# Queries and keys of an attention layer in two 16-bit-float parts instead of three

## The chip, the cores and the metric

The kernel runs on one core of a Trainium2 chip. A core has five engines that run their own instruction streams and meet through semaphores: TensorE (PE, matmul, with its weight loads shown apart as PEld), VectorE (DVE), ScalarE (ACT), GpSimd (POOL) and SyncE (SP, which only issues transfers here). Matmul results land in PSUM, eight banks of 2 KB per partition. The metric is the device time of the whole program in microseconds, lower is better.

## What is computed

Two transformer layers over four sequences of 2048 tokens with 256 features, all inputs and outputs in 32-bit floats. Layer 0 is causal linear attention plus a ternary projection. Layer 1 is the one the change touches: softmax attention with 16 query heads that share 4 key heads of 16 features, plus a mixture of 8 experts. Cut to what matters:

```python
scores = jnp.einsum('bghnd,bhsd->bghns', q, k)      # 16 features per head
attn = jax.nn.softmax(scores / 4.0, axis=-1)        # over 2048 keys
out = jnp.einsum('bghns,bhsd->bghnd', attn, v)
```

with `q = xn @ Wq + bq`, `k = xn @ Wk + bk`, `v = xn @ Wv + bv`.

## The kernel before

Each of the four sequences goes through two stages.

**Tile stage.** Sixteen tiles of 128 tokens. One turn of the loop works on tile i+1 (first projections), tile i (linear attention) and tile i-1 (layer 1's projections and experts). For tile i-1 it also splits the 320 query and key columns of `qkv` into three 16-bit parts whose sum carries nearly all bits of the 32-bit value: ACT writes the first (`high_part`, L608), DVE takes it off (`rest_part`, L876), rounds the rest (`middle_part`, L882) and takes that off (`low_part`, L891). ACT and POOL copy the parts into token-major rows (`qtok`, `qrows`, `ktok`; L615 to L633, L481, L484), PE transposes them (`to_rows`, L1260: 8 blocks for queries, 8 for keys), and ACT copies the transposes into `q1`, `k1` and `k2` (L640, L647). In the gaps PE computes, as "early" blocks, scores of which DVE keeps only the row maxima (L1316 and L939).

**Attention stage.** 16 groups (four blocks of 512 queries, four key heads) of 16 steps; a step is 128 keys against 4 heads of 512 queries. Heads lie in pairs: one at rows 0 to 63 of the array and one at rows 64 to 127, so two matmuls of at most 64 rows run side by side. A pair of heads takes two passes in turn, 64 rows (`k1` with `q1`, L1419) and 34 rows (`k2` with `q2`, L1422), added up in PSUM. The last two of the 34 rows subtract the row maximum. ACT takes the exponential of each pair (L722, 128x1024), and PE multiplies the result by the values in 32-bit floats (`weighted`, L1432, always for the step before). Between them stand the maxima blocks for later queries: 440 per sequence, spread over the first 237 steps (`tiles_of_step`), so 203 steps have two, 34 have one and the last 19 none. A block is two matmuls of 64 rows (L1316), one for each side, and two DVE reductions (L939).

**What sets the order.** All orders are written out by hand, per engine. On PE a step is: first block, two passes for pair 0, two for pair 1, second block if there is one, then `weighted`. The blocks use a ring of three PSUM banks (`M_RING`), one bank per side, so a block's first matmul can only be issued when both its banks are free, and that means that the first side of the block before has been read by DVE:

```python
pe.wait_ge(s["m_read"], m_entry(b, "max", m, 1) + 1)
max_tile(MAXIMA[m], [m_bank(...) for side in range(2)], "m_ps")
```

The scores use two entries of two banks (`S_RING`), so pair p of a step waits for the exponential of pair p of the step before. At keys 6 and 14 of a group PE also transposes new shift rows (`shift_rows`, L1446) and ACT copies them to `q2` (L701); at key 2 the output of the group before is turned (`to_queries`, L1456); once per query block the result is projected (L1479).

**Start.** POOL clears buffers, `qrows` among them (L397), and then builds constants. The ternary weights are worked out by DVE and turned by PE (L1092). The first token statistics (L778) follow when the weights have landed.

## Time and profile before

| | us |
|---|---|
| median of 3 runs | 4087.47 (4085.13 to 4087.48) |
| the profiled execution, own time | 4087.29 |
| its span, first to last instruction | 4085.4 |
| PE busy | 3956.3 (97%) |
| DVE busy | 3377.0 (83%) |
| ACT busy | 2697.7 (66%) |
| POOL busy | 639.2 (16%) |

The span is 1.9 us shorter than the execution's own time. Matmul ends are modelled by the profiler, so PE's 97% includes overlaps of a matmul with the next. The weight-load rows (PEld) show better where PE stood still and for whom. Times in a timeline row are microseconds from the span's start.

### The profile page before, as it was taken

The numbers are of one execution on the slowest core, as the hardware profiler recorded it, in microseconds if no ns is written. First come the engines' busy times: TensorE is split into PE (matmuls) and PEld (weight loads), VectorE is DVE, ScalarE is ACT, GpSimd is POOL, SyncE is SP. The second block draws the span as 40 slices with busy tenths as digits, with TensorE's granted clock in tenths as the row PEclk, the third lists the DMA queues.
The fourth block names the chain that finished last, engine by engine and source line by source line (L and its number), as shares of the span: only waits on it lengthen the run. The fifth ranks groups of instructions, "written<-read, shape, count | busy, mean of one in ns | idle before, by whom it ended". The sixth has DMA issues, their size and how long they took to land.

```text
span 4085.4 us, 78355 instructions
## 1 busy us (share of the span) xinstructions
PE 3956.3 (97%) x31494; PEld 1561.9 (38%) x31494; DVE 3377.0 (83%) x6806; ACT 2697.7 (66%) x3650; POOL 639.2 (16%) x1309
## 2 busy tenths in 40 slices
PE   7999999999899999999989999999998999999999
PEld 4664222222566322222256632222225663222222
DVE  4898999995489899899558989999955898998994
ACT  3446777778344687777834468778773446877777
POOL 4442000000344100000034410000003441000000
PEclk9999999999999999999999999999999999999999
DMA  1000000000000000000000000000000000000000
GB/s 50 14 14 19 1 11 1 11 6 1 15 16 14 17 1 12 5 8 6 1 17 14 14 17 1 11 12 1 6 1 16 14 13 15 1 11 12 1 6 6
DMA packets 43414, 42.56 MB, mean 10 GB/s; under 512 B 8112, under 2 KB 42800, under 8 KB 43056
## 3 DMA queue, kind: packets, MB, share of 16 engines
q1 hardware_dynamic: 43056, 37.57, 2.9%
q8 instruction: 251, 4.11, 0.4%
q14 instruction: 107, 0.88, 0.1%
HBM read 20.78 MB, written 16.78 MB: 9 GB/s over the span
## 4 chain that ended last, share of the span: by engine, by line
PE 91%; DVE 5%; ACT 3%; issue 1%; POOL 0%; SPq 0%; DMA 0%; DVEq 0%; ACTq 0%; POOLq 0%
PE bank L1432 24%; PE bank L1316 15%; PE bank L1419 11%; PE bank L1422 10%; PE bank L1130 3%; PE bank L1305 3%; PE bank L1243 3%; PE bank L1254 3%; PE bank L1236 2%; ACT am L722 2%; PE bank L1170 2%; DVE mx L939 2%; PE bank L1117 2%; PE bank L1193 2%; PE bank L1185 1%; PE bank L1479 1%
## 5 line engine op out<-in xcount | busy, mean ns | idle before, releaser
L939 DVE TENSOR_REDUCE mx<-bank 128x1 f32<-128x512 f32 x4096 | 2572.4, 683 | 149.8 <-PE bank L1316 142.7
L722 ACT ACTIVATE am<-bank 128x1024 f32<-128x1024 f32 x2048 | 1984.9, 1021 | 570.0 <-PE bank L1422 566.1
L1432 PE MATMUL bank<-am,v 128*32 128x512 f32 x8192 | 1091.4, 605 | 2.6 <-ACT am L722 2.6
L1316 PE MATMUL bank<-k,q 64*128 64x512 bf16 (+2 forms) x4224 | 797.7, 380 | 32.3 <-DVE mx L939 20.3
L1419 PE MATMUL bank<-q,k 64*128 64x512 bf16 x4096 | 781.6, 378 | 6.1 <-ACT am L722 1.3
L1422 PE MATMUL bank<-q,k 34*128 34x512 bf16 x4096 | 779.8, 377 | 0.0
L1316 PEld LDWEIGHTS bank<-k,q 64*128 64x128 bf16 x4224 | 199.3, 93 | 1133.7 <-DVE mx L939 991.3
L521 POOL TENSOR_TENSOR qrows<-mmax,minus_one 128x8 bf16<-128x8 f32 x128 | 29.5, 231 | 2413.9 <-DVE mmax L947 2413.9
L1419 PEld LDWEIGHTS bank<-q,k 64*128 64x128 bf16 x4096 | 202.1, 95 | 273.6 <-ACT am L722 138.7
L1422 PEld LDWEIGHTS bank<-q,k 34*128 34x128 bf16 x4096 | 200.9, 95 | 191.5
L1432 PEld LDWEIGHTS bank<-am,v 128*32 128x32 f32 x8192 | 161.8, 108 | 282.2 <-issue 275.7
L557 ACT ACTIVATE phik<-bank 128x256 f32<-128x256 f32 x64 | 24.5, 383 | 261.7 <-PE bank L1130 261.7
L823 DVE TENSOR_TENSOR am<-bank,causal 128x512 f32<-128x512 f32 x256 | 159.0, 684 | 30.6 <-PE bank L1170 30.6
L1045 DVE RECIPROCAL rden<-bank 128x16 f32<-128x16 f32 x64 | 16.5, 258 | 202.4 <-PE bank L1456 200.7
L1130 PE MATMUL bank<-wqkv,xnT 128*128 128x512 f32 x256 | 136.2, 658 | 2.0 <-ACT xnT L542 2.0
L1305 PE MATMUL bank<-woe,am 128*128 128x256 f32 x512 | 130.4, 399 | 0.4
L1243 PE MATMUL bank<-wu,xn2T 128*128 128x512 f32 x256 | 126.6, 617 | 0.0
L1254 PE MATMUL bank<-wve,xn2T 128*128 128x512 f32 x256 | 120.9, 595 | 0.0
L582 ACT ACTIVATE osb<-bank 128x256 f32<-128x256 f32 x64 | 24.5, 383 | 140.4 <-PE bank L1210 140.4
L640 ACT ACTIVATE k<-bank 128x1024 bf16<-128x1024 bf16 x64 | 65.5, 1023 | 64.9 <-PE bank L1260 64.9
L608 ACT ACTIVATE am<-qkv 128x320 bf16<-128x320 f32 x64 | 30.0, 470 | 116.5 <-DVE qkv L858 116.5
L1236 PE MATMUL bank<-w,xn2T 128*128 128x392 f32 x256 | 105.1, 535 | 0.4
(166 smaller groups left out, 3871.1 us busy)
## 6 DMA issues: line engine op xcount, KB each, us to landing
xin<-in_L_attn_x_dram SPq DMA_DIRECT2D x64, 128.0 KB, 2.0
xres_dram<-xn2T SPq DMA_DIRECT2D x64, 128.0 KB, 1.7
yt<-xres_dram SPq DMA_DIRECT2D x16, 512.0 KB, 3.9
out_dram<-yt SPq DMA_DIRECT2D x16, 512.0 KB, 2.9
wqkv<-in_L_attn_W_qkv_dram SPq DMA_DIRECT2D x1, 768.0 KB, 5.5
wu<-in_L_ffn_Wu_dram SPq DMA_DIRECT2D x2, 256.0 KB, 4.9
wve<-in_L_ffn_Wv_dram SPq DMA_DIRECT2D x2, 256.0 KB, 5.2
woe<-in_L_ffn_Wo_dram SPq DMA_DIRECT2D x1, 512.0 KB, 5.2
```

The costliest lines, as they stand in the source:

```text
L722: a.activation(probs[step % PROBS_RING][:, 2 * pair:2 * pair + 2, :], score_banks(entry), ACT.Exp, scale=HD ** -0.5).then_inc(s["s_read"], 1)
L823: v.tensor_tensor(am_rows[j][:, r, :, :, :], bk_(j, r).rearrange("p (c i q) -> p c i q", c=C, i=2), causal[:].unsqueeze(1).unsqueeze(1).br ...
L939: v.reduce_max(mx[pu % MAX_RING][:, side, r:r + rows, column:column + 1] if rows == 1 else mx[pu % MAX_RING][:, side, r:r + rows, column], ...
L1130: last = mm(bk_(j, 2), xnT[j][:, c, :], wqkv[:, c, D:3 * D], start=c == 0, stop=c == C - 1)
L1236: last = mm(bk_(j, 0)[:, 0:QKV1 + E], xn2T[j][:, c, :], w1[:, c, :], start=c == 0, stop=c == C - 1)
L1243: last = mm(bk_(j, 1), xn2T[j][:, c, :], wu[:, c, :], start=c == 0, stop=c == C - 1)
L1254: last = mm(bk_(j, 2), xn2T[j][:, c, :], wve[:, c, :], start=c == 0, stop=c == C - 1)
L1305: last = mm(bk_(j, 2)[:, 0:D], sT[j][:, c, :], woe[:, c, :], start=c == 0, stop=c == ER // P - 1)
L1316: last = mm(banks_of_sides[side][:, i * wide:(i + 1) * wide], q1[half, jj, at:at + P], k1[half, jj // 2, key:key + wide], start=True, stop ...
L1419: mm(score_banks(entry)[:, side, :], k1[half, g, key], q1[half, jj, at], start=True, stop=False)
L1422: last = mm(score_banks(entry)[:, side, :], k2[some, g, key], low[some, :], start=False, stop=True)
L1432: last = mm(banks[HB * h:HB * (h + 1), O_BANK, :], v1[:, kc, grp % KV, :], probs[step % PROBS_RING][:, h, :], start=kc == 0, stop=kc == KC ...
```

## The change

Queries and keys are split into two terms of 16-bit float (`float16`, 11 significant bits) instead of three of `bfloat16` (8 bits). Since `float16` has a small exponent range, a bound on queries and on keys is worked out once at the start from the weights and biases, weights and biases are multiplied by powers of two, and the exponential's scale, an immediate before, is now a 128x1 operand `undo` that takes the powers out again. Per head there are now 48 rows (high, high, low of the query against high, low, high of the key) and two rows for the shift, so the scores of a pair take one pass of 50 rows. The maxima blocks use 48 rows instead of 64.

```diff
-                    for side in range(2):
-                        half = slice(side * HALF, (side + 1) * HALF)
-                        mm(score_banks(entry)[:, side, :], k1[half, g, key], q1[half, jj, at], start=True, stop=False)
-                    for side in range(2):
-                        some = slice(side * HALF, side * HALF + ROWS2)
-                        last = mm(score_banks(entry)[:, side, :], k2[some, g, key], low[some, :], start=False, stop=True)
+                    for side in range(2):
+                        rows = slice(side * HALF, side * HALF + ROWS)
+                        last = mm(score_banks(entry)[:, side, :], k1[rows, g, key], full[rows, :], start=True, stop=True)
...
-                                     scale=HD ** -0.5).then_inc(s["s_read"], 1)
+                                     scale=undo[:]).then_inc(s["s_read"], 1)
...
-            for i in range(2):
-                g.memset(qrows[:, i * TILES // 2:(i + 1) * TILES // 2, :], 0.0).then_inc(s["filled"], 1)
+            for i in range(2):
+                g.memset(qrows[:, i * TILES // 2:(i + 1) * TILES // 2, :, :, :], 0.0).then_inc(s["filled"], 1)
...
+            dve.wait_ge(s["tern_ps"], 1)
+            v.tensor_tensor(squares, w1[:, :, 0:NQK_], w1[:, :, 0:NQK_], ALU.mult).then_inc(s["squares"], 1)
...
+            dve.wait_ge(s["norms_ps"], 1)
+            for i, some in enumerate(parts):
+                v.reduce_max(square_max[:, i:i + 1], bk_(0, 2)[:, some], AX_X).then_inc(s["square_max"], 1)
+            dve.wait_ge(s["root"], 1)
...
+            for i, some in enumerate(parts):
+                v.tensor_scalar(w1[:, :, some], w1[:, :, some], upscale[:, i:i + 1], TOP, ALU.mult, ALU.mult).then_inc(s["scaled"], 1)
...
-                    to_rows(key_rows_bank(t_), [ktok[j][:, i // KV, i % KV, :, :].rearrange("p s d -> p (s d)") for i in range(2 * KV)]
+                    to_rows(key_rows_bank(t_), [ktok[j][:, i, :, :].rearrange("p s d -> p (s d)") for i in range(KV)]
...
-                            half = slice(side * HALF, (side + 1) * HALF)
+                            half = slice(side * HALF, side * HALF + SHIFT)
```

`qrows` holds 2 x 8192 elements per partition instead of 2 x 4592. On ACT the split is now `query_highs` and `key_highs`; on DVE `query_lows`; on POOL one subtraction for the keys' low parts.

TensorE in the attention stage, a step with one maxima block and then one with two. Before (L1316 a maxima block, L1419 and L1422 the two passes of a pair, L1432 `weighted`):

```order
L1316 MATMUL bank<-k,q 128x512 x2
L1419 MATMUL bank<-q,k 128x512 x2
L1422 MATMUL bank<-q_2,k 128x512 x2
L1419 MATMUL bank<-q,k 128x512 x2
L1422 MATMUL bank<-q_3,k 128x512 x2
L1432 MATMUL bank<-am,v 32x512 x4
L1316 MATMUL bank<-k,q 128x512 x2
L1419 MATMUL bank<-q,k 128x512 x2
L1422 MATMUL bank<-q_2,k 128x512 x2
L1419 MATMUL bank<-q,k 128x512 x2
L1422 MATMUL bank<-q_3,k 128x512 x2
L1316 MATMUL bank<-k,q 128x512 x2
```

The same place after (L1335 a maxima block, L1438 the one pass of a pair, L1448 `weighted`):

```order
L1335 MATMUL bank<-k,q 128x512 x2
L1438 MATMUL bank<-q_2,k 128x512 x2
L1438 MATMUL bank<-q_3,k 128x512 x2
L1448 MATMUL bank<-am,v 32x512 x4
L1335 MATMUL bank<-k,q 128x512 x2
L1438 MATMUL bank<-q_2,k 128x512 x2
L1438 MATMUL bank<-q_3,k 128x512 x2
L1335 MATMUL bank<-k,q 128x512 x2
```

Two passes fewer lie between one maxima block and the next thing; the order of the rest is the same.

VectorE at the start of the program, from its last small memset to the first token statistics. Before:

```order
L768 MEMSET spare 128x1
L769 MEMSET spare 128x1
L770 MEMSET spare 128x1
L778 BN_STATS st<-xin 128x6
L780 MEMSET carry_v 128x1
```

After:

```order
L759 MEMSET spare 128x1
L766 TENSOR_TENSOR am<-w 128x640
L767 SCALAR_TENSOR_TENSOR am<-bias_row 128x320
L771 TENSOR_REDUCE bias_max<-am 128x1 x2
L774 TENSOR_REDUCE square_max<-bank 128x1 x2
L777 SCALAR_TENSOR_TENSOR bound<-square_max,bias_max 128x2
L780 TENSOR_SCALAR bound<-bound 128x2
L782 TENSOR_SCALAR spread<-bound 128x2
L784 TENSOR_TENSOR power<-spread,bound 128x2
L786 TENSOR_TENSOR power<-spread,power 128x2
L788 RECIPROCAL upscale<-power 128x2
L789 TENSOR_TENSOR undo<-power 128x1
```

Behind these stand the product for `undo`, four scalings of weights and biases, and only then the first statistics (L803).

## Rows read from the trace of the kernel before

**Rows 1.** The page's part 4, the chain that ended last, by engine.
```profile
PE 91%; DVE 5%; ACT 3%; issue 1%; POOL 0%; SPq 0%; DMA 0%; DVEq 0%; ACTq 0%; POOLq 0%
```

**Rows 2.** Busy by stretch: PE, PEld, DVE, ACT, POOL (x), clock, DMA share, GB/s.
```profile
362.24:1036.00 673.76, 662.66 (x5374) 187.95 (x5370) 573.34 (x962) 521.18 (x558) 20.39 (x91) 1.00 0.02 7
```

**Rows 3.** Timeline of one step with two blocks: start, duration, work, [idle before <-releaser].
```profile
638.16 0.39 PE L1316 MATMUL bank<-k,q 64*128 64x512 bf16 x2
...
638.38 0.38 PE L1419 MATMUL bank<-q,k 64*128 64x512 bf16 x2
...
639.08 1.94 ACT L722 ACTIVATE am<-bank 128x1024 f32<-128x1024 f32 x2 [0.55 <-PE bank L1422]
639.33 0.10 PEld L1316 LDWEIGHTS bank<-k,q 64*128 64x128 bf16 x2 [0.41 <-DVE mx L939]
...
639.65 0.16 PEld L1432 LDWEIGHTS bank<-am,v 128*32 128x32 f32 x8 [0.23 <-issue]
...
640.65 0.39 PE L1316 MATMUL bank<-k,q 64*128 64x512 bf16 x2
```

**Rows 4.** DVE's reductions: timeline in the same step, and their durations over the run.
```profile
638.58 1.29 DVE L939 TENSOR_REDUCE mx<-bank 128x1 f32<-128x512 f32 x2
```
```profile
L939 DVE TENSOR_REDUCE mx<-bank x4096: 657/681/694, 125.1 to 4029.4; 128x1 f32<-128x512 f32 x193, 128x2 f32<-128x512 f32 x2, 128x4 f32<-128x512 f32 x1
```

**Rows 5.** Timeline of PE, a step with one block, start to start.
```profile
592.21 0.39 PE L1316 MATMUL bank<-k,q 64*128 64x512 bf16 x2
```
```profile
594.40 0.39 PE L1316 MATMUL bank<-k,q 64*128 64x512 bf16 x2
```

**Rows 6.** Timeline of ACT, two steps among the last 19 without maxima blocks.
```profile
999.36 3.91 ACT L722 ACTIVATE am<-bank 128x1024 f32<-128x1024 f32 x4 [0.93 <-PE bank L1422]
...
1003.60 1.02 ACT L722 ACTIVATE am<-bank 128x1024 f32<-128x1024 f32 x1 [0.33 <-PE bank L1422]
```

**Rows 7.** Groups of ACT by form: busy us, mean ns, idle before.
```profile
L576 ACT ACTIVATE osb<-bank,eps_rows 128x512 f32<-128x512 f32 x64 | 43.7, 682 | 14.9 <-PE bank L1185 14.9
...
L711 ACT ACTIVATE osb<-bank 128x512 f32<-128x512 f32 x64 | 38.7, 605 | 4.7 <-PE bank L1432 4.7
```

**Rows 8.** Timeline, weight loads of the key transposes of one tile.
```profile
222.87 0.45 PEld L1260 LDWEIGHTS bank<-ident_b,ktok 128*128 128x128 bf16 x8 [0.23 <-issue]
```

**Rows 9.** Timeline of ACT at the last tile of the first sequence.
```profile
348.87 0.47 ACT L608 ACTIVATE am<-qkv 128x320 bf16<-128x320 f32 x1 [2.38 <-DVE qkv L858]
...
351.64 0.57 ACT L596 ACTIVATE am<-bank 128x512 f32<-128x512 f32 x1
```

**Rows 10.** Timeline of the program's start.
```profile
4.24 7.79 POOL L397 MEMSET qrows<- 128x4592 bf16 x2
...
14.81 0.15 DVE L745 TENSOR_SCALAR delta<-delta 128x1 f32<-128x1 f32 x1
...
16.81 1.11 PE L1092 MATMUL bank<-ident,am 128*128 128x128 f32 x4 [2.23 <-DVE am L752]
...
20.19 0.43 DVE L778 BATCH_NORM_STATS2 st<-xin 128x6 f32<-128x256 f32 x1 [1.99 <-DMA xin<-in_L_attn_x_dram]
...
21.19 0.57 POOL L428 TENSOR_TENSOR rstd<-rstd,minus_half 128x1 f32<-128x1 f32 x1
```

**Rows 11.** Busy by stretch, PE alone: length, PE busy (x), clock, DMA share, GB/s.
```profile
353.03:356.45 3.42, 1.18 (x19) 1.00 0.01 2
356.45:359.86 3.41, 3.41 (x23) 0.50 0.00 0
1056.18:1059.59 3.41, 2.40 (x30) 1.00 0.00 0
```

**Rows 12.** The chain in order of time: the same eight matmuls in two tiles.
```profile
223.86 1.93 PE bank L1305 x8
```
```profile
357.11 3.30 PE bank L1305 x8
```

More of the change, by code:

```diff
@@ L21 @@
 F32 = mybir.dt.float32
-BF16 = mybir.dt.bfloat16
+F16 = mybir.dt.float16
 U32 = mybir.dt.uint32
@@ L167, in two_layers @@
         ident = sb("ident", [P, P])
-        ident_b = sb("ident_b", [P, P], BF16)
+        ident_h = sb("ident_h", [P, P], F16)
         causal = sb("causal", [P, P])
         head_rows = sb("head_rows", [P, 8])
+        square_max = sb("square_max", [P, 2])
+        bias_max = sb("bias_max", [P, 2])
+        bound = sb("bound", [P, 2])
+        spread = sb("spread", [P, 2])
+        power = sb("power", [P, 2])
+        upscale = sb("upscale", [P, 2])
+        undo = sb("undo", [P, 1])
+        half = sb("half", [P, 2])
         eps_pick = sb("eps_pick", [P, G])
@@ L228, in two_layers @@
         NQK = D + KV * HD
-        part = [[am[j][:].bitcast(BF16)[:, 6 * ER + i * NQK:6 * ER + (i + 1) * NQK] for i in range(3)] for j in range(W)]
-        qtok = [phiqx[j][:].bitcast(BF16)[:, H * HALF:2 * H * HALF].rearrange("p (h s d) -> p h s d", h=H, d=HD) for j in range(W)]
         probs = [am[j][:].rearrange("p (h q) -> p h q", h=G) for j in range(PROBS_RING)]
@@ L245, in two_layers @@
         phiqx u0_ps um state at_ps am ot_ps osb den_ps rden on onT_ps onT y0_ps x1 st2 mv2 rstd2 xn2 xn2T_ps xn2T prj_ps u_ps ve_ps
-        qkv part0 rest part1 part2 qtok_h qtok_a ktok v1 qa_ps qa kt_ps kt topv topi topf dv edv gsum w1st w2nd
+        qkv qhigh qlow khigh ktok v1 qa_ps qa kt_ps kt topv topi topf dv edv gsum w1st w2nd
         g1 g2 gw tu su sv x1b sg sT_ps sT y1_ps xres
-        early_ps early_read m_ps m_read mmax m1 mrest m2 s_ps s_read av osb1 rden1""".split()
+        squares norms_ps square_max bias_max root bound spread power undo scaled early_ps early_read m_ps m_read mmax m1 mrest m2 s_ps s_read av osb1 rden1""".split()
         s = {n: sem("s_" + n) for n in names + ["odd_even"]}
@@ L757, in _ @@
             for j in range(W):
[L758 to L759 removed]
+                for first in (3, 7):
+                    v.memset(ktok[j][:, :, first, 0:2], SHIFT_UNIT).then_inc(s["k_rows"], 1)
             dve.wait_ge(s["const"], CONSTS)
@@ new lines, in _ @@
+            dve.wait_ge(s["power"], 1)
+            v.reciprocal(upscale[:], power[:]).then_inc(s["power"], 1)
+            v.tensor_tensor(undo[:], power[:, 0:1], power[:, 1:2], ALU.mult).then_inc(s["power"], 1)
+            dve.wait_ge(s["power"], 3)
+            v.tensor_scalar(undo[:], undo[:], HD ** -0.5 / (TOP * TOP), None, ALU.mult).then_inc(s["undo"], 1)
+            for i, some in enumerate(parts):
+                v.tensor_scalar(w1[:, :, some], w1[:, :, some], upscale[:, i:i + 1], TOP, ALU.mult, ALU.mult).then_inc(s["scaled"], 1)
+                v.tensor_scalar(bias1_row[:, some], bias1_row[:, some], upscale[:, i:i + 1], TOP, ALU.mult, ALU.mult
+                                ).then_inc(s["scaled"], 1)
@@ L773, in _ @@
+            dve.wait_ge(s["scaled"], 4)
             for b in range(B):
@@ L1097, in _ @@
             pe.wait_ge(s["k_rows"], 3 * W)
+            pe.wait_ge(s["squares"], 1)
+            for c in range(C):
+                last = mm(bk_(0, 2)[:, 0:D + KV * HD], ones[:], am[0][:, c * (D + KV * HD):(c + 1) * (D + KV * HD)], start=c == 0, stop=c == C - 1)
+            last.then_inc(s["norms_ps"], 1)
+            pe.wait_ge(s["scaled"], 4)
             for b in range(B):
@@ L1411, in scores @@
                     qt, g = divmod(grp, KV)
-                    entry, jj, low = s_entry(b, "pair", step, pair), 2 * g + pair, q2[(2 * grp + pair) % Q2_RING]
-                    at, key = slice(qt * QB, (qt + 1) * QB), slice(kc * P, (kc + 1) * P)
+                    entry, full = s_entry(b, "pair", step, pair), q2[(2 * grp + pair) % Q2_RING]
+                    key = slice(kc * P, (kc + 1) * P)
                     pe.wait_ge(s["s_read"], entry + 1)
```

175 lines of the change are left out of this document (84 added, 91 removed).

## The prediction

> **What bounds the kernel now.** I read the chain of waits first: PE carries 91% of it [rows 1], so a change that takes matmuls away seems to pay in full. Per sequence the attention stage lasts 673.76 us with PE busy for 662.66 [rows 2]. It has 256 steps, and the change takes two of the passes from each. So the step is what has to be read, in the timeline, and there the question is which wait ends last before each piece of PE's work.
>
> A step with two maxima blocks runs from 638.16 to 640.65, 2.49 us [rows 3]. It falls into two halves. From the first block to the second: 638.16 to 639.33, 1.17 us. From the second block to the next first: 639.33 to 640.65, 1.32 us. In the first half PE has the block (638.16 to 638.38, 0.22) and four passes of the same size, 5 x 0.22 = 1.09 us, and then waits some 0.08 us; the row at 639.33 says for whom, DVE's reduction [rows 3]. Follow that chain: the block's matmuls take 0.39 us [rows 3], DVE starts the first side at 638.58 [rows 4], needs 0.68 to 0.69 us, so it ends at 639.27, and 0.06 us later PE starts the second block. The ring of three banks asks for this: matmul, reduction, release is 1.17 us whatever else PE does. The second half holds no wait for another engine: the block until `weighted` starts is 0.32, `weighted` the rest, 1.00 us [rows 3]. The change takes nothing from it.
>
> So in these steps the four passes are cover for DVE's chain. With two passes gone PE's work in the first half is 3 x 0.22 = 0.66 us and its wait grows from 0.08 to 0.51 us. **The step stays at 2.49 us.** DVE could do four reductions in less (pairs of them, 1.29 for two with the overlap, come at 0.60 each [rows 4], 2.4 for four), so it isn't DVE's rate that holds the step but the round trip through the ring plus 1.32 us of PE's own.
>
> **The change part by part**, per sequence unless said otherwise.
>
> *Two-block steps, 203 of 256:* 0. This holds for those with shift rows or an output turned too, since these stand in the second half.
>
> *One-block steps, 34:* here no round trip is inside the step. It lasts 592.21 to 594.40, 2.19 us [rows 5]: block 0.22, four passes 0.87, `weighted` with its lead-in 1.10. Two passes less make 1.76, a gain of 0.43. What is late next is ACT. In the new step the first exponential can start 0.22 + 0.39 + 0.04 = 0.65 us after the block, and the pair of exponentials lasts 1.94 [rows 3] plus what the new scale operand costs. For that operand the nearest row is the ACTIVATE with a 128x1 operand, 682 ns against 605 without [rows 7]: 0.08. It is another function, so I keep 0 as the lower bound and take 0.09 per exponential, the row's difference rounded up; a cost below nothing has no row in its favour. The pair then ends at 0.65 + 1.94 + 0.18 = 2.77, and pair 1 of the next step, which needs that bank, starts at 2.83 and ends its pass at 3.05, where the second block was due at 1.76 + 1.17 = 2.93. That gives 0.11 back: gain 0.31 per plain one-block step. Where shift rows follow, ACT's copy of 0.6 comes in between and the gain is about 0.15. With some 27 plain steps, 5 with shift rows and 2 with an output turned (0.4): 8.4 + 0.8 + 0.8 = 10 us at most; I take 9. With a free scale operand it would be 34 x 0.42 = 14, and if ACT's copies and the waits on the ring collide more than I see, 6.
>
> *No-block steps, 19:* two steps last 999.36 to 1003.60, 4.24 us, of which ACT is busy 3.91 [rows 6]. ACT is nearly the bound already. Its own minimum is 1.97 per step, and with 0.09 per exponential 2.15, against 2.12 now. So no gain but 0.03 x 19, a loss of 0.5 us. With a free operand the gain is 0.15 x 19 = 3.
>
> *Tile stage:* this stage is one unbroken run of PE work. Only the key transposes change, 8 to 4 per tile. Eight loads take 0.45 us [rows 8], of which the last is 0.10, so one is 0.05; four fewer save 0.22 us. Times 64 tiles of the whole program: 14 us, at the worse end 10. The split copies that ACT, DVE and POOL lose are hidden behind PE there and pay nothing, except at the last tile of a sequence, where PE has run out of other work. There ACT needs from 348.87 to 351.64, 2.77 us, to come from the new projections to the experts' tanh [rows 9]. After the change two copies (0.6 and 0.4) and the small gate exponential (0.2 with its wait 0.3) stand there: 1.5. The chain behind tanh moves up by some 1.2, times 4: 5 us. Bounds 0 and 8.
>
> *Start, once:* two delays in a row. POOL's clearing of `qrows` grows from 7.79 us for 2 x 4592 elements [rows 10] to 7.79 x 8192 / 4592 = 13.9, and the constants stand behind it on POOL: +6.1. PE's turn of the ternary weights ended at 17.92 [rows 10] and will at 24.1. Behind that stands the new bound on queries and keys: squares of 640 columns (0.85, scaled from the 512-wide reduction's 0.68 [rows 4]), four matmuls of 320 columns (8 of 256 take 1.93 [rows 12], so 1.2, and 0.3 until read), two maxima 0.65, POOL's power 0.57 [rows 10] and a hand-over 0.1, seven dependent small operations at 0.19 each (the small one at 14.81 takes 0.15 [rows 10]) 1.35, four scalings 1.2: together 6.2. The statistics start at 30.3 instead of 20.19 [rows 10]: +10 us, bounds 7 and 14.
>
> **The sum.** +10 (start) - 14 (key transposes) - 5 (last tiles) - 4 x 9 (one-block steps) + 4 x 0.5 (no-block steps) = -43. The profiled execution's own time was 4087.29, 0.2 below the median of the runs, so **4087.3 - 43 = 4044 us**, 1.1% less. The matmul time removed is 1024 x 4 x 0.22 / 2 = 440 us; nine tenths of it become waits. With each term at its better end: 7 - 14 - 8 - 56 - 12 = -83, 4004. At the worse end: 14 - 10 - 0 - 24 + 3 = -17, 4070.
>
> **The rivals.**
>
> *The passes pay in full.* If the maxima blocks did not wait for DVE's release, every step would lose 0.43 us: 4087 - 440 + 10 - 19 = 3638. The wait at 639.33 for DVE, present already while PE is full, speaks against it. Partly (a shorter round trip, or DVE reading ahead) it could be true; 0.1 us per two-block step would bring 80 us more, 3964.
>
> *PE's clock falls.* PE will now stand still for half a microsecond in each step of 2.49. When its clock fell to 1.2 GHz in this trace, it had been busy 1.18 of 3.42 us before; after a stretch of 2.40 in 3.41 it kept 2.4 GHz [rows 11]. In the new step it is at work for 1.98 of 2.49 us, much nearer to the second case than to the first, so I think that it holds. At the lower clock the same eight matmuls take 3.30 instead of 1.93 us, 1.7 times [rows 12]; a two-block step would be 1.98 x 1.7 = 3.4 us, 0.9 more, 730 us if all 812 did it. From a share of 6% of the steps on, the gain is gone; at a quarter of them the time is 4044 + 183 = 4227.
>
> The Trainium skill, page "TensorE: Matmul & The Clock Gate", section "A second HAM failure mode: psum-queue depth-cycling", speaks against this change: it reports that a kernel whose PE idles briefly and often between groups of matmuls, since its PSUM banks go round, saw the clock swing between its two levels. By that rule the rival above would be the outcome; the trace has no stretch with such a rhythm of half-microsecond waits, and the nearest row, 2.40 in 3.41, kept the high level.
>
> *Nothing to measure.* If ACT, with longer exponentials, eats the one-block steps too, -7 or so is left: 4080.
>
> *float16 matmuls run slower than bfloat16.* No row has one. The 32-bit ones are the far bound: `weighted` takes 1.00 us for two runs of 512 columns in each column group [rows 3], 0.5 a run against 0.22. At twice the price the block in the second half costs 0.22 more, 812 x 0.22 = 180 us, and the two passes save nothing elsewhere: above 4200.
>
> **How the numbers follow.** My forecast and its bounds 0.78; part of the passes paying beyond the range 0.05, in full 0.02; nothing to measure 0.07; clock falls 0.05; slower matmuls or another loss 0.03. Everything is measurable from about 0.2%, 8 us. Range 4006 to 4081: it takes in the bounds nearly whole and the rival with nothing to measure, and leaves out the far ones. Faster by over 0.2%: 0.85; within 0.2%: 0.07; slower: 0.08.
>
> **What would show it.** Right: steps with two blocks still 2.49 us apart, PEld of the second block idle about 0.5 us with DVE as its releaser; one-block steps near 1.8 to 1.9; exponentials of 1.11 us; the first statistics near 30 us; key transposes in 0.25; clock 1.00 in the attention stage. Wrong: two-block steps clearly below 2.45 (then the round trip is not what I read), or a granted clock of 0.50 anywhere between 370 and 1020 us.

## The result and the profile after

| | before | changed kernel |
|---|---|---|
| median of the runs, us | 4087.12 (4085.13 to 4087.48, 4 runs) | 4034.92 (4032.90 to 4037.12, 4 runs) |
| profiled execution, its own time | 4087.29 | 4034.57 (span 4032.9) |
| mean granted clock of PE | 0.991 | 0.992 |

The ratio of the times is 0.9873, with a 95% interval of 0.9856 to 0.9890: 52 us less, where 43 were forecast. The first thing to read is again the chain of waits, then busy time by stretch. The page of the changed kernel, busy time and part 4; its second line answers [rows 1]:

```profile
PE 3586.1 (89%) x26634; PEld 1369.1 (34%) x26634; DVE 3339.4 (83%) x6696; ACT 2730.5 (68%) x3330; POOL 544.4 (14%) x1183
...
PE 65%; DVE 18%; ACT 13%; issue 3%; POOL 1%; ACTq 0%; DVEq 0%; POOLq 0%
```

PE's share of the chain falls from 91% to 65%; most of what it loses goes to DVE (5 to 18%) and ACT (3 to 13%). The matmul time is gone and the chain now runs through the engines that PE waits for. The same stretch as in [rows 2], from the first exponential of sequence 0; columns: length, PE, PEld, DVE, ACT, POOL busy (x), clock, DMA share, GB/s:

```profile
367.70:1036.00 668.30, 576.55 (x4237) 145.40 (x4238) 575.91 (x966) 562.86 (x560) 19.05 (x93) 1.00 0.02 7
```

Both stretches end at 1036.00, inside the next tile stage, so neither length is that of the attention stage: from its first exponential to its last, by their starts, the stage is 652.6 us long instead of 663.5. PE is busy 86 us less in the stretch. Now the step with two blocks, which answers [rows 3]: the timeline of the changed kernel from one block to the first block of the next step (L1335 is a maxima block, L1438 the scores, L1448 `weighted`, L711 the exponential, L957 DVE's reduction):

```profile
599.00 0.39 PE L1335 MATMUL bank<-k,q 48*128 48x512 f16 x2
...
599.71 2.12 ACT L711 ACTIVATE am<-bank,undo 128x1024 f32<-128x1024 f32 x2 [0.29 <-PE bank L1438]
600.16 0.10 PEld L1335 LDWEIGHTS bank<-k,q 48*128 48x128 f16 x2 [0.60 <-DVE mx L957]
600.17 0.39 PE L1335 MATMUL bank<-k,q 48*128 48x512 f16 x2 [0.31 <-DVE mx L957]
...
601.49 0.39 PE L1335 MATMUL bank<-k,q 48*128 48x512 f16 x2
```

From 599.00 to 600.17 is 1.17 us and to 601.49 another 1.32: 2.49, to the hundredth what it was. The first half now ends with PE standing still for 0.31 us by the record (the ends of matmuls are modelled: by starts, three groups of 0.22 fill 0.66 of the 1.17 and 0.51 is empty), and DVE is what ends the wait.

The step with one block answers [rows 5], and what follows it. Timeline of PE in the changed kernel:

```profile
594.58 0.39 PE L1335 MATMUL bank<-k,q 48*128 48x512 f16 x2
...
596.33 0.39 PE L1335 MATMUL bank<-k,q 48*128 48x512 f16 x2
...
597.46 0.39 PE L1438 MATMUL bank<-q,k 50*128 50x512 f16 x2 [0.53 <-ACT am L711]
...
597.69 0.38 PE L1335 MATMUL bank<-k,q 48*128 48x512 f16 x2
```

1.75 us instead of 2.19. Then pair 1 waits for a bank that ACT is still reading (the row at 597.46), and the second block comes 1.36 after the first instead of 1.17: 0.19 is given back.

The steps without blocks answer [rows 6]. Timeline of ACT, the last ten exponentials of sequence 0 and of their groups on the page (duration 1114 ns, against 1021 ns before):

```profile
998.22 10.17 ACT L711 ACTIVATE am<-bank,undo 128x1024 f32<-128x1024 f32 x10
```
```profile
L711 ACT ACTIVATE am<-bank,undo 128x1024 f32<-128x1024 f32 x2048 | 2154.8, 1114 | 363.8 <-PE bank L1438 358.2
```

Ten exponentials without a gap in 10.17 us: (10.17 - 1.11) / 9 = 1.007 each, 2.01 us a step where it had been 2.12. ACT alone bounds these steps now.

**Where the time went.** Each stage is cut at the starts of its first and last exponential. The times are per sequence and averaged; the tile stage of sequence 0 is counted from the first statistics and is 5.9 us shorter:

| stage | before, us | after, us | over the run | forecast |
|---|---|---|---|---|
| start, to the first statistics | 20.2 | 31.6 | +11.4 | +10 |
| tile stage (gap between two attention stages) | 351.6 | 345.8 | -23.3 | -19 |
| attention stage | 663.6 | 653.3 | -41.3 | -34 |
| end, from the start of the last exponential | 13.7 | 14.3 | +0.7 | 0 |
| sum | | | -52.5 | -43 |

Inside the attention stage the starts of the blocks on PE give the intervals. (`tiles_of_step` gives 442 blocks per sequence: 205 steps with two, 32 with one and 19 without, where I had 440, 203, 34 and 19.) The commonest values in sequence 0, with how many there are:

| interval | before | after |
|---|---|---|
| first half of a two-block step | 1.17 | 1.17 (147), 1.36 behind one-block steps (17) |
| second half | 1.32 | 1.32 (137) |
| one-block step | 2.19 (20), 2.24 (1), 2.30 (4) | 1.75 (17), 1.87 to 1.99 (4), 2.07 to 2.08 (4) |
| with shift rows, with output | 2.53 (5), 2.78 (2) | 2.28 to 2.29 (5), 2.34 (2) |
| step without blocks, where ACT bounds it | 2.12 on average | 2.01 |

Summed over every step, from the starts on PE: the one-block steps get 11.6 to 12.0 us shorter per sequence and the halves behind them 3.1 to 3.2 longer, which is 34 us less over the run. The steps without blocks get 1.3 to 1.5 shorter per sequence, 6 in all (fewer than 19 x 0.11, since a few of them, such as those with an output or shift rows turned, hardly changed). The other halves of two-block steps get 3 shorter in all, and the first exponential comes 0.2 to 0.6 us sooner behind its block, which makes the stage 1.6 longer as it is cut here. That is -34.3 - 5.7 - 2.9 + 1.6 = -41.3, the whole of the row.

The tile stage, by the start of the eight matmuls with `woe`, tile to tile (timeline of PE, changed kernel):

```profile
213.65 1.99 PE L1324 MATMUL bank<-woe,am 128*128 128x256 f32 x8
233.75 1.99 PE L1324 MATMUL bank<-woe,am 128*128 128x256 f32 x8
```

20.10 us a tile, where the kernel before has 20.33, and this in nine of the sixteen tiles: 2.0 us. The first three intervals went from 18.25 to 18.14 (0.3 us together), the last two from 18.36 and 12.86 to 17.37 and 11.54 (2.3 us), and the two ends of the stage, from the last exponential to the first of these rows and from the last of them to the first exponential, are 0.6 and 0.5 us shorter on average: 5.8 with rounding.

The start, answering [rows 10]. Timeline of the changed kernel:

```profile
4.29 13.79 POOL L404 MEMSET qrows<- 128x8192 f16 x2
...
25.06 2.47 PE L1115 MATMUL bank<-am,ones 128*128 128x320 f32 x4 [1.08 <-DVE am L766]
...
31.59 0.43 DVE L803 BATCH_NORM_STATS2 st<-xin 128x6 f32<-128x256 f32 x1
```

### The profile page after: what moved, and what is told of

Same layout as the page of the kernel before. It is cut to its first block, busy times and chain, and to the rows that moved or that the text cites. A ratio compares the mean times of both kernels' runs of the same rounds, so it can differ in the third digit from the quotient of the medians.

```text
span 4032.9 us, 68256 instructions
## 1 busy us (share of the span) xinstructions
PE 3586.1 (89%) x26634; PEld 1369.1 (34%) x26634; DVE 3339.4 (83%) x6696; ACT 2730.5 (68%) x3330; POOL 544.4 (14%) x1183
## 4 chain that ended last, share of the span: by engine, by line
PE 65%; DVE 18%; ACT 13%; issue 3%; POOL 1%; ACTq 0%; DVEq 0%; POOLq 0%
PE bank L1448 18%; PE bank L1335 14%; DVE mx L957 13%; ACT am L711 11%; PE bank L1150 3%; PE bank L1263 3%; PE bank L1274 3%; PE bank L1256 3%; PE bank L1438 2%; PE bank L1324 2%; PE bank L1190 2%; PE bank L1137 2%; PE bank L1213 2%; PE bank L1205 2%; PE bank L1493 1%
## 5 line engine op out<-in xcount | busy, mean ns | idle before, releaser
L957 DVE TENSOR_REDUCE mx<-bank 128x1 f32<-128x512 f32 x4096 | 2576.6, 682 | 124.3 <-PE bank L1335 111.7
L711 ACT ACTIVATE am<-bank,undo 128x1024 f32<-128x1024 f32 x2048 | 2154.8, 1114 | 363.8 <-PE bank L1438 358.2
L1448 PE MATMUL bank<-am,v 128*32 128x512 f32 x8192 | 1093.5, 606 | 4.0 <-ACT am L711 2.5
L1335 PE MATMUL bank<-k,q 48*128 48x512 f16 (+2 forms) x4224 | 797.8, 380 | 248.3 <-DVE mx L957 235.3
L1438 PE MATMUL bank<-q,k 50*128 50x512 f16 x4096 | 669.8, 379 | 94.1 <-ACT am L711 76.7
L1335 PEld LDWEIGHTS bank<-k,q 48*128 48x128 f16 x4224 | 198.6, 92 | 1287.4 <-DVE mx L957 1146.3
L1438 PEld LDWEIGHTS bank<-q,k 50*128 50x128 f16 x4096 | 199.5, 94 | 457.5 <-ACT am L711 377.0
L528 POOL TENSOR_TENSOR qrows<-mmax,per_unit 128x8 f16<-128x8 f32 x128 | 29.6, 231 | 2387.2 <-DVE mmax L965 2387.2
L1448 PEld LDWEIGHTS bank<-am,v 128*32 128x32 f32 x8192 | 161.8, 108 | 264.6 <-issue 247.9
L618 ACT ACTIVATE qrows<-qkv 128x512 f16<-128x512 f32 x64 | 40.3, 630 | 116.3 <-DVE qkv L883 116.3
L500 POOL TENSOR_TENSOR am<-am,g 128x512 f32<-128x512 f32 x64 | 66.8, 1043 | 384.7 <-DVE g L930 379.2
L1324 PEld LDWEIGHTS bank<-woe,am 128*128 128x128 f32 x512 | 92.0, 189 | 16.3 <-ACT am L648 1.2
L690 ACT ACTIVATE q<-bank 128x512 f16<-128x512 f16 x128 | 76.6, 598 | 17.2 <-PE bank L1460 9.8
```

What stands on the lines that cost most here:

```text
L711: a.activation(probs[step % PROBS_RING][:, 2 * pair:2 * pair + 2, :], score_banks(entry), ACT.Exp, scale=undo[:]).then_inc(s["s_read"], 1)
L957: v.reduce_max(mx[pu % MAX_RING][:, side, r:r + rows, column:column + 1] if rows == 1 else mx[pu % MAX_RING][:, side, r:r + rows, column], ...
L1324: last = mm(bk_(j, 2)[:, 0:D], sT[j][:, c, :], woe[:, c, :], start=c == 0, stop=c == ER // P - 1)
L1335: last = mm(banks_of_sides[side][:, i * wide:(i + 1) * wide], q1[half, jj, at:at + P], k1[half, jj // 2, key:key + wide], start=True, stop ...
L1438: last = mm(score_banks(entry)[:, side, :], k1[rows, g, key], full[rows, :], start=True, stop=True)
L1448: last = mm(banks[HB * h:HB * (h + 1), O_BANK, :], v1[:, kc, grp % KV, :], probs[step % PROBS_RING][:, h, :], start=kc == 0, stop=kc == KC ...
```

## The experiments

The theory: **the round trip through the ring of three banks (matmul, DVE's reduction, release) holds the first half of every two-block step, so PE's passes there are worth nothing; they pay only in one-block steps and steps without blocks.** The rivals: the passes pay everywhere and something new in the change takes it back; or the loss is spread over the new operand, the clearing and the shorter ACT cover. Ratios are to the kernel before, run on the same chip (4087.1 to 4088.0 us). The changed kernel itself was measured on one chip (4034.9), so differences to it carry that spread of 0.9 us between chips.

**1. The second pass left out of the kernel before.** Its scores lack the terms of the 34 rows.

```
-                        mm(score_banks(entry)[:, side, :], k1[half, g, key], q1[half, jj, at], start=True, stop=False)
-                    for side in range(2):
-                        some = slice(side * HALF, side * HALF + ROWS2)
-                        last = mm(score_banks(entry)[:, side, :], k2[some, g, key], low[some, :], start=False, stop=True)
+                        last = mm(score_banks(entry)[:, side, :], k1[half, g, key], q1[half, jj, at], start=True, stop=True)
```

> The kernel before with the 34-row pass (L1422) left out and everything else kept: bfloat16, three parts, immediate scale, long copies. What is left out: the low-order terms of the scores and the subtraction of the row maximum. Theory (the round trip through the ring of three maxima banks, 1.17 us, sets the first half of a two-block step): these steps stay at 2.49 us; only one-block steps (2.19 to about 1.76, with ACT giving some back) and the last steps without blocks (2.12 to 1.97 or somewhat less) gain. Per sequence 31 x 0.35 + 19 x 0.15 = 14 us, in all about -50 to -60 us: 4030 to 4040. Rival (the passes pay in full): 0.43 us in each of 1024 steps, -440 us: about 3650.

Measured: 4019.66 us (4019.25 to 4020.16), ratio 0.9832 (0.9816 to 0.9849), 68 us less. The gap between attention stages stays at 351.6; the stage is 646.8, 16.9 less. Timeline of PE in this kernel:

```profile
640.81 0.39 PE L1316 MATMUL bank<-k,q 64*128 64x512 bf16 x2
...
641.98 0.39 PE L1316 MATMUL bank<-k,q 64*128 64x512 bf16 x2 [0.35 <-DVE mx L939]
...
643.30 0.39 PE L1316 MATMUL bank<-k,q 64*128 64x512 bf16 x2
```

1.17 and 1.32 without anything else of the change. The passes alone are worth 68 us of the 440 us of matmul time, and most of the rest has become waiting for DVE. It is also more than the 50 to 60 that I worked out. The one-block steps get 12.3 us shorter per sequence, where I had 10.9, and the steps without blocks 3.7, where I had 2.9: they last 1.97 and 1.83 in turn, and I had taken 1.97 for ACT's minimum. Timeline of ACT in this kernel, the last 26 exponentials of sequence 0:

```profile
985.75 24.75 ACT L722 ACTIVATE am<-bank 128x1024 f32<-128x1024 f32 x26 [0.62 <-PE bank L1419]
```

(24.75 - 1.02) / 25 = 0.95 us each, 1.90 a step.

**2. The single pass of the changed kernel issued twice**, into the same bank, so the scores are doubled.

```
-                        last = mm(score_banks(entry)[:, side, :], k1[rows, g, key], full[rows, :], start=True, stop=True)
+                        mm(score_banks(entry)[:, side, :], k1[rows, g, key], full[rows, :], start=True, stop=False)
+                    for side in range(2):
+                        rows = slice(side * HALF, side * HALF + ROWS)
+                        last = mm(score_banks(entry)[:, side, :], k1[rows, g, key], full[rows, :], start=False, stop=True)
```

> The changed kernel with its one 50-row pass per pair issued twice (the second adds to the first, so the scores are doubled): PE has as many passes as before, everything else is the change. Theory: two-block steps stay at 2.49; one-block steps go back to 2.19, which with the stall that disappears behind them is about +0.25 each; steps without blocks 2.01 to about 2.2. Per sequence 31 x 0.25 + 19 x 0.2 = 11.5, in all +46: about 4080. Rival (the gain of the change came from somewhere else, the tile stage or ACT, and the passes are worth nothing): 4035. Rival (passes pay in full): 4475.

Measured: 4099.68 us (4098.31 to 4101.46), ratio 1.0029 (1.0018 to 1.0040). The change without its saving of passes is 12 us slower than the kernel before, and the passes are worth 65 us here (4099.7 - 4034.9), as in experiment 1. Attention stage 669.8; halves 1.17 and 1.32; one-block steps 2.18; steps without blocks 2.41 and 2.01 in turn. So apart from its passes the change costs time: the start's 11 less the tile stage's 23 would leave a gain of 12, and some 24 are missing. Experiment 5 looks for them in the exponentials.

**3. DVE's reductions over half the columns, in the changed kernel.** The maxima leave out keys 256 to 511 of each block in these reductions.

```
-                    scores = bank_ if rows == 1 else bank_.rearrange("p (r k) -> p r k", r=rows)
+                    scores = bank_[:, 0:256] if rows == 1 else bank_.rearrange("p (r k) -> p r k", r=rows)
```

> The changed kernel with each maxima reduction over 256 of its 512 columns (the other half of the keys is left out of the maximum): a reduction takes about 0.42 instead of 0.68 us, matmuls unchanged. Theory: the round trip falls from 1.17 to 0.90 us, still above PE's 0.66 in that half, so a two-block step is 0.90 + 1.32 = 2.22: -0.27 x 812 = -220 us and a little more in the steps with an output turned, 3800 to 3820. Rival (not the round trip but something of PE's own keeps the step at 2.49): 4030.

**4. The same cut in the kernel before**, which leaves out the same keys.

> The same edit in the kernel before. Theory: in the first half PE's own block and four passes, 5 x 0.22 = 1.09, stand above the round trip of 0.90, so the step falls only from 2.49 to 2.41: -0.08 x 812 = -65 us and a little at outputs, 4005 to 4020. The two edits together: the change would be worth some 200 us where reductions are short, against 52 as it is. Rival (DVE's rate or its release alone sets the step in both kernels): the same gain here as in the changed kernel, -220.

Measured: 3864.32 us (3861.20 to 3866.91), ratio 0.9450 (0.9434 to 0.9466) for the changed kernel, 4010.89 us (4009.83 to 4012.01), ratio 0.9811 (0.9794 to 0.9827), for the one before. Timelines of PE, the changed kernel with short reductions and then the kernel before with them:

```profile
629.54 0.39 PE L1335 MATMUL bank<-k,q 48*128 48x512 f16 x2
...
630.45 0.39 PE L1335 MATMUL bank<-k,q 48*128 48x512 f16 x2
...
631.77 0.39 PE L1335 MATMUL bank<-k,q 48*128 48x512 f16 x2
```
```profile
637.61 0.39 PE L1316 MATMUL bank<-k,q 64*128 64x512 bf16 x2
...
638.70 0.38 PE L1316 MATMUL bank<-k,q 64*128 64x512 bf16 x2
...
640.01 0.39 PE L1316 MATMUL bank<-k,q 64*128 64x512 bf16 x2
```

With a shorter reduction the first half is 0.91 us in the changed kernel, 0.26 less (a reduction went from 0.68 to 0.41 us), and 1.09 in the kernel before, where PE's five groups of 0.22 are the bound. The second half stays at 1.32 in both. This is the crossing that the theory asks for: with full reductions the change is worth 52 us, with short ones 4010.9 - 3864.3 = 147 us. I had expected some 200. The kernel before came out as expected; the changed kernel missed my 3800 to 3820 by 44 us or more: ACT, at 2.01 us a step, is close behind a step of 2.23, and steps near one-block ones are held by it (one-block steps last 1.98 there).

**5. The scale of the exponential as a number in the instruction** instead of the column `undo`. It leaves out the product of the two powers of two that come from the weights.

```
-                                     scale=undo[:]).then_inc(s["s_read"], 1)
+                                     scale=0.25 / (TOP * TOP)).then_inc(s["s_read"], 1)
```

> The changed kernel with the exponential's scale as an immediate number again (0.25 / 4096 / 4096) instead of the 128x1 operand; left out: the powers of two worked out from the weights, so the exponents are off by them. Theory: each exponential falls from 1.11 to 1.02 us; two-block steps don't notice (ACT has 2.12 of 2.49 us), one-block steps and the last steps without blocks do. The attention stage should take what it takes in the kernel before without its low pass, 646.8 instead of 653.3 us per sequence: -26 us, 4009. Rival (the operand is hidden behind PE and DVE everywhere): 4035.

Measured: 4007.83 us (4006.93 to 4009.27), ratio 0.9808 (0.9791 to 0.9824): 27 us less than the changed kernel. Group of the page:

```profile
L711 ACT ACTIVATE am<-bank 128x1024 f32<-128x1024 f32 x2048 | 1974.0, 1023 | 492.2 <-PE bank L1438 486.0
```

1023 ns without the operand and 1114 with it: 91 ns, 186 us over the run, of which 27 reach the end. With the operand the halves behind one-block steps take 3.7 us more per sequence, the steps without blocks 2.2 and the one-block steps 0.8: the wait of 0.19 in pair 1 is there only with the operand. That closes the account from a second side: -68 (passes, experiment 1) + 27 (operand) + 11 (start) - 23 (tile stage) = -53, for 52 measured. The Trainium skill, page "ScalarE: Activation LUTs", section "What ACT_TABLE_LOAD costs", gives some 93 ns for each [128,1] pointer operand and an overlap of some 93 ns between instructions that follow each other. The rows agree with the first (91 ns) and come near the second (1.114 - 1.007 = 0.107 us).

**6. The clearing cut to what must be zero**, the fourth group of rows, 2 x 2048 elements for 2 x 8192.

```
-                g.memset(qrows[:, i * TILES // 2:(i + 1) * TILES // 2, :, :, :], 0.0).then_inc(s["filled"], 1)
+                g.memset(qrows[:, i * TILES // 2:(i + 1) * TILES // 2, :, 3, :], 0.0).then_inc(s["filled"], 1)
```

> The changed kernel with only the quarter of qrows cleared at the start that nothing else writes first (the shift columns and their padding), 2 x 2048 elements instead of 2 x 8192. Theory: POOL's clearing falls from 13.79 to about 3.5 us, the constants come 10 us earlier, but the weights land at about 19.9 us and hold the bound computation instead: squares start at 20.1 instead of 24.09, so the gain is 4 us: 4031. Rival (the clearing pays in full): 4025. Nothing else moves.

Measured: 4034.36 us (4032.83 to 4035.28), ratio 0.9870 (0.9854 to 0.9887), not to be told from the changed kernel: the 4 us that I expected are missing. Timeline of its start:

```profile
12.63 1.12 PE L1107 MATMUL bank<-ident,am 128*128 128x128 f32 x4 [2.23 <-DVE am L741]
...
20.77 0.83 DVE L766 TENSOR_TENSOR am<-w 128x640 f32<-128x640 f32 x1 [7.28 <-DMA woe<-in_L_ffn_Wo_dram]
...
28.27 0.43 DVE L803 BATCH_NORM_STATS2 st<-xin 128x6 f32<-128x256 f32 x1
```

The clearing takes 3.55 us for 13.79, and the ternary turn comes 10.2 us earlier (22.87 in the changed kernel), the squares only 3.3, since they then wait for the load of the weights: a second wait that the clearing had covered. So the statistics come 3.3 us earlier. The first exponential comes at 365.0 for 367.7. Of those 2.7 us the gaps between attention stages (346.4, 346.3, 346.9 for 345.8, 346.4, 345.3) give 2.1 back and the attention stage of sequence 0, 653.7 for 652.6, another 1.1. In that stage PE's clock falls at its start here, which it did not in the changed kernel (see "The clock" below).

**7. `weighted` split.** If the first half is a wait of 0.51 us and the second is PE's own work, part of the second should fit into the first. Here `weighted` of the step before runs in two parts, 128 columns ahead of the second block and 384 behind it. The split also cuts a group's first key block, the one that starts the sums, and this kernel leaves a part of the output's sums out. I take it that the start of the second part discards what the first has summed for its 128 columns; no run tests that by itself.

```
+                    first = 128 if step >= 1 and len(tiles) == 2 else 0
+                    if first:
+                        weighted(step - 1, slice(0, first))
...
-                        weighted(step - 1)
+                        weighted(step - 1, slice(first, QB))
```

> The changed kernel with weighted cut in two where a step has two blocks: its first 128 columns before the second block, the other 384 after it. Theory: PE has 0.5 us idle in the first half (round trip 1.17, own work 0.66) and none in the second (1.32). The first part costs about 0.43 with its changes between 16 and 32 bit, so 1.09 in the first half, hidden; the second half falls to about 1.10 and is then held by the same round trip or by DVE's rate of 0.60 per reduction: a two-block step of 2.40 instead of 2.49, steps with shift rows 0.2 less. Per sequence 160 x 0.09 + 21 x 0.2 = 18, in all -75 us: 3960 (3950 to 3990). Rival (the idle time is not usable, or the extra changes between number formats eat it): 4035 or more.

**8. The same with the short clearing.**

> Both edits, the cut weighted and the small clearing: the gains should add, -4 more than the cut alone: 3956.

Measured: 4016.25 us (4013.60 to 4017.70), ratio 0.9825 (0.9809 to 0.9842), and 4011.70 us (4010.78 to 4014.30), ratio 0.9815 (0.9799 to 0.9832). Both missed their numbers by over 50 us. The short clearing brings 4.5 us here, where alone it brought nothing clear. Timeline of PE with the split (experiment 7):

```profile
637.78 0.39 PE L1335 MATMUL bank<-k,q 48*128 48x512 f16 x2
...
638.53 0.43 PE L1448 MATMUL bank<-am,v 128*32 128x128 f32 x8
...
638.97 0.39 PE L1335 MATMUL bank<-k,q 48*128 48x512 f16 x2
...
640.17 0.39 PE L1335 MATMUL bank<-k,q 48*128 48x512 f16 x2
```

A plain step is 1.19 + 1.20 = 2.39 us, 0.10 shorter. Behind a one-block step it is another matter. The same view, 41 us earlier:

```profile
596.75 0.39 PE L1335 MATMUL bank<-k,q 48*128 48x512 f16 x2
...
597.89 0.39 PE L1438 MATMUL bank<-q,k 50*128 50x512 f16 x2 [0.53 <-ACT am L711]
598.21 0.43 PE L1448 MATMUL bank<-am,v 128*32 128x128 f32 x8
598.57 0.39 PE L1335 MATMUL bank<-k,q 48*128 48x512 f16 x2
...
599.74 0.39 PE L1335 MATMUL bank<-k,q 48*128 48x512 f16 x2
```

Pair 1 waits for ACT as before; now the first part of `weighted` stands behind it, and the second block, queued behind that part on PE, comes 1.82 us after the first, where it came at 1.36 in the changed kernel; the whole step is 2.99 against 2.67. Over sequence 0 the second halves get 27 us shorter, the first halves 11 longer and those behind one-block steps another 13. A wait put ahead of a block delays the whole round trip that starts with it.

**9. The split only where the probabilities are there in time:** not at key blocks 1, 7 and 15, nor behind a one-block step. This computes all of the reference.

```
+                    late = kc in (1, 7, 15) or step < 2 or len(tiles_of_step(step - 1)) < 2
+                    first = 128 if len(tiles) == 2 and not late else 0
+                    if first:
+                        weighted(step - 1, slice(0, first))
```

> As the cut of weighted into 128 and 384 columns, but only in two-block steps where the second scores pass is not late: not at keys 1, 7 and 15 of a group (behind the copies of sums and shift rows on ACT) and not behind a one-block step. Theory: in the run with the cut everywhere plain two-block steps fell to 2.39 us, and what was given back lay in just those steps, where PE waits for ACT ahead of the first part and so issues the second block late. Without them a group loses 1.2 to 1.4 us of 40.5: per sequence -17, in all -68: 3967 (3960 to 3980). Rival (the rest of the gain is lost in another way, ACT's own rate): 4010.

**10. This and the short clearing.**

> The same with the small clearing of qrows added: 1 to 4 us less than without it, 3965.

Measured: 3976.58 us (3972.31 to 3983.64), ratio 0.9728 (0.9712 to 0.9744), and 3972.06 us (3971.83 to 3979.88), ratio 0.9717 (0.9701 to 0.9733): 2.7 and 2.8% below the kernel before, the two fastest versions of this study. The forecasts were 10 and 7 us too low, the first still inside its range, and the runs of the two overlap, so they are not told apart. Timeline of PE in experiment 9, one plain step:

```profile
636.16 0.39 PE L1335 MATMUL bank<-k,q 48*128 48x512 f16 x2
...
637.35 0.39 PE L1335 MATMUL bank<-k,q 48*128 48x512 f16 x2
...
638.55 0.39 PE L1335 MATMUL bank<-k,q 48*128 48x512 f16 x2
```

2.39 us again, and now without the late steps: the stage lasts 638.0 to 641.3 us instead of 652.6 to 653.7. The freed half microsecond is usable, if work is put into it.

**11. The key transposes done twice**, eight per tile as in the kernel before; the four more go to columns that nothing reads.

```
-                    to_rows(key_rows_bank(t_), [ktok[j][:, i, :, :].rearrange("p s d -> p (s d)") for i in range(KV)]
+                    to_rows(key_rows_bank(t_), [ktok[j][:, i % KV, :, :].rearrange("p s d -> p (s d)") for i in range(2 * KV)]
```

> The changed kernel with eight key transposes per tile again (the four blocks turned twice, the copies unused). Theory: the tile stage is one run of PE work, so each of 64 tiles takes 0.22 us more: +14 us, 4049; the other part of the tile stage's gain, some 2 us per sequence at the last tile, stays. Rival (PE's work in the tile stage is not the bound and the whole gain came from shorter copies on ACT and DVE): 4035.

Measured: 4041.50 us (4041.16 to 4042.81), ratio 0.9887 (0.9870 to 0.9903): 6.6 us more than the changed kernel, neither of the two. Timeline of PE, two tiles:

```profile
214.93 1.99 PE L1324 MATMUL bank<-woe,am 128*128 128x256 f32 x8
235.25 1.99 PE L1324 MATMUL bank<-woe,am 128*128 128x256 f32 x8
```

20.32 us a tile, so the four transposes do cost 0.22 us there, as priced. But the tile period is longer in nine of the sixteen tiles alone: 9 x 0.22 = 2.0 per sequence. The first three intervals are 18.13 with eight transposes and 18.14 with four, the last two 17.60 and 11.32 against 17.37 and 11.54, the same sum. Four sequences of 2.0 make 8, close to the 6.6. The way from the last exponential to the first tile moves by 1.4 us between the sequences of the changed kernel and by 2.2 here, more than is missing. In the second interval PE is busy for 17.88 of 18.14 us in the changed kernel and for 17.99 of 18.13 here, so it has gaps there that take the work up; in the tile from 213.65 to 233.75 of the changed kernel it is busy for all of the 20.10.

## Why the prediction was right, and where its terms were off

The sign, the range and the likeliest case held: 4034.9 against 4044 (4006 to 4081). The mechanism of the main term held too. That the sum came so near is luck in part. The key transposes were put 6 us too high, the rest of the tile stage 10 us too low, and the steps without blocks, with the wrong sign, 8 us off; in part these cancel. Taken by its own steps:

**Two-block steps, 0.** Right: 2.49 us, 1.17 and 1.32, PE's wait grown to 0.51. Experiment 1 shows it without the rest of the change, and experiments 3 and 4 show that the reduction sets the first half once PE's passes are fewer: the half moved by 0.26 when the reduction went from 0.68 to 0.41. Over all 205 steps what is left is -3 us, besides the halves behind one-block steps, which the next term holds. The removed matmul time is 1024 x 2 x 0.216 = 442 us; the sum as I wrote it, with 0.22, makes 451 and not 440. And the 673.76 us that I called the attention stage are a stretch that reaches some 9 us into the next tile stage; no term rests on it.

**One-block steps, -36 (9 per sequence).** Right: -34 (8.4 to 8.8 per sequence). The gain of 0.43 in the step held (0.44). Of what follows, the stall of pair 1 behind ACT was put at 0.11 and measured 0.19; the mechanism, the bank that ACT still reads, was the one that the row at 597.46 shows, and without the operand the stall is gone (experiments 1 and 5). Steps with shift rows gained 0.25 where 0.15 was worked out.

**Steps without blocks, +2.** This step failed, in sign: about -6. I took 1.97 us per step for ACT's minimum from [rows 6], where four exponentials last 3.91. But the last of them counts whole, so the distance from one start to the next is only (3.91 - 1.02) / 3 = 0.96, and that still holds a short wait in the middle: the pair in [rows 3] gives 1.94 - 1.02 = 0.92, so 1.84 per step. With the operand it is 1.007 and 2.01. ACT had room of 0.28 us in a step of 2.12 and not of 0.15, and the operand took 0.17 of it. Experiments 1 and 5 (1.97 and 1.83 in turn, 1.90 on average) show that steps below 1.97 occur.

**Key transposes, -14.** Mis-sized: about -8 by the tiles, 7 by experiment 11. The price per tile held (20.33 to 20.10), but I multiplied by all 64 tiles, and experiment 11 shows that it is paid in nine of sixteen. That "this stage is one unbroken run of PE work" was the sentence at fault: in the first tiles PE has gaps (17.88 of 18.14 us). What it waits for there I did not look into.

**Last tiles, -5.** Mis-sized: the last two intervals bring 2.3 per sequence, 9 in all, and the stage's end 0.5 more, of which a part is the low clock that the kernel before has there in sequences 0 and 2. (The first three intervals and the way from the last exponential to the first tile, 1.3 and 2.5 us over the run, were not in the working.) ACT's way from the new projections to the tanh, 2.77 us in [rows 9], is 1.12 now and not 1.5. Timeline of ACT in the changed kernel:

```profile
356.94 0.63 ACT L618 ACTIVATE qrows<-qkv 128x512 f16<-128x512 f32 x1 [2.38 <-DVE qkv L883]
...
358.06 0.60 ACT L606 ACTIVATE am<-bank 128x512 f32<-128x512 f32 x1
```

Between the two rows stand the key copy (0.40) and the small gate exponential (0.19, at 357.79), without the wait of 0.3 that I had added. That would explain 0.4 of the 1.1 us missing per sequence; the interval before it, which also fell by 0.99, was not in my working at all.

**Start, +10.** +11.4 (the statistics at 31.59 for 20.19), as the chain was laid out: the clearing 13.79 for 13.9, then the dependent steps. The four matmuls of 320 columns took 2.51 us until DVE read them (25.06 to 27.57) where 1.5 was estimated, and that is 1.0 of the 1.4 missing. I had scaled them from 1.93 us, the price at 2.4 GHz [rows 12], but so early TensorE runs slower. Timeline of PE in the changed kernel, four 32-bit turns of 128x128 at the start and four in the attention stage:

```profile
22.87 1.12 PE L1107 MATMUL bank<-ident,am 128*128 128x128 f32 x4 [2.23 <-DVE am L741]
...
414.52 0.66 PE L1470 MATMUL bank<-ident,osb 128*128 128x128 f32 x4
```

From the 3.30 us of [rows 12], the price at 1.2 GHz, the estimate would have been 3.30 / 8 x 4 x 320 / 256 = 2.06 for the matmuls instead of 1.2. But the clearing was read as the only thing that holds the squares; experiment 6 shows the weights' load 3.3 us before it.

**The clock.** The rival of a falling clock did not come about in the steady steps: 1.00 over the stage of sequence 0, with half a microsecond of standing still in each 2.49 us. The rule of the Trainium skill that spoke against the change (page "TensorE: Matmul & The Clock Gate", section "A second HAM failure mode: psum-queue depth-cycling") does not show here. Inside an attention stage the clock fell at one place, the first steps of sequences 1 to 3, which I had not named. Busy by stretch, changed kernel: ahead of the fall in sequence 1, the same place in sequence 0, and behind the fall (columns as above):

```profile
1364.70:1368.10 3.40, 1.99 (x17) 0.74 (x16) 2.23 (x4) 3.14 (x4) 0.23 (x1) 1.00 0.20 67
```
```profile
366.30:369.70 3.40, 1.99 (x17) 0.74 (x16) 2.25 (x4) 3.16 (x4) 0.23 (x1) 1.00 0.16 43
```
```profile
1368.30:1370.00 1.70, 1.70 (x10) 0.41 (x12) 1.60 (x4) 1.29 (x2) 0.00 (x0) 0.50 1.06 373
```

After 1.99 us of work in 3.40, PE gets 1.2 GHz from 1368.1 to 1371.5. This happens in sequences 1 to 3, whose stages last 653.4 to 653.8, and not in sequence 0, with 652.6: some 1 us each, 3 in all. Sequence 0 has the same 1.99 us in 3.40 ahead of the place and is spared. In experiment 6, where all of this comes 2.7 us earlier, it is not: the clock reads 0.50 from 366.8 to 370.2 and the stage lasts 653.7. So the work ahead does not decide it alone; what does stays open. In the kernel before, sequences 0 and 2 show the low clock one stage earlier, in the last tile, as [rows 11] and [rows 12] have it for sequence 0.

**The operand.** Its 0.09 per exponential held (0.091). In the working a free operand would have brought 5 more per sequence in the one-block steps and 3.5 in those without blocks, 34 in all; experiment 5 measured 27, of it 18 in and behind the one-block steps and 9 in those without blocks.

The rivals "in full" and "partly" fell with experiment 1, where the passes alone left the halves at 1.17 and 1.32; "nothing to measure" fell with the measured time, and slower float16 matmuls with the first profile (0.22 from a block to the next group, as in [rows 3]).

## What to carry to other kernels

An engine with 91% of the chain can still have most of its work lying over another wait: split a step at its waits, and ask of each half what would end it if the engine had nothing to do. Matmuls taken away from the half that a bank's round trip holds pay nothing until other work moves into the room, and that work must not wait for something of its own ahead of the next block (experiment 7 lost what experiment 9 gained). When a cost is multiplied by a count of stages, look at one of each kind first: here nine of sixteen tiles paid, and seven did not. And when a duration is taken from one place of the trace to another, take it from a row at the clock that holds there.

## What the runs showed that I had not expected

- Exponentials overlap across steps too: ten in 10.17 us, 1.007 us apart at 1.114 each, so a pair's duration (2.12) is not the minimum of a step (2.01).
- A column operand for the scale costs 91 ns per exponential (1023 to 1114 ns), 186 us of ACT time for 2048 of them, and 27 us of the program on an engine that is busy for 68% of it.
- Four 32-bit matmuls of 128x320 took 2.47 us at the program's start, 0.62 each, while eight of 128x256 take 1.99 later, 0.25 each, which would make 0.31 for 320 columns. The profile gives the start a granted clock of 1.00, but its first reading of the clock is at 40.3 us. The rows around it speak for the low clock: four 32-bit turns of 128x128 take 1.12 us at 22.87 and 0.66 at 414.52, in one program.
- The low clock came in the first steps of the attention stage in three sequences of four, behind the same work, about 1 us each; with the whole moved by 2.7 us (experiment 6) it came in sequence 0 too.
